# Starting a softmax's exponentials while the last row maxima of the same group are still being taken, and extra TensorE products ahead of some scores

### What is the reference?

```python
x = L0_attn_x
xn = _layernorm(x, axis=-1)
x = x + _L0_attn_ref(xn, ...) + _L0_ffn_ref(xn, ...)
# attention, after q, k (rotated) and v:
scores = jnp.einsum('bhtd,bhsd->bhts', q, k) / scale
scores = jnp.where(causal, scores, -jnp.inf)
probs = jax.nn.softmax(scores, axis=-1)
attn = jnp.einsum('bhts,bhsd->bhtd', probs, v)
# experts:
gout = xt @ Wg.T
topv, topi = jax.lax.top_k(gout, K)
w = jax.nn.softmax(topv, axis=-1)
h = jax.nn.silu(g) * v          # g, v: each expert's two up products
```

### Which lines change?

Group 0's units are ordered anew, so that the maxima of its first 512 queries are known after 12 units. They are turned and loaded on their own ("half 0"), the main loop starts after 14 instead of 18 pairs of group 0 and without pairs of group 1, and the second half of the maxima is turned at step 2. The columns of the query operand are laid out by halves of 512 queries. The number of score pairs at each step (`SCORES_COUNT`) is changed; after step 17 as many are done as before. A product of 256 columns whose result is overwritten is put ahead of the scores of pairs 10 to 17 of group 0 and 0 to 5 of group 1 (`KEEP_BUSY`). The prefix sum of the routing moves from GpSimd to one scan on VectorE. The scatters, the transposition of the combine weights, the loading of expert rows, the first expert visits and the second batch's q come at later steps. The diff, cut to its core:

```diff
--- before.py
+++ after.py
@@ -112,16 +112,21 @@
 MASKS = sum(HAS_DIAGONAL)
 
 S_UNITS = []
-for _w in range(2):
-    for _kind in ([[(4, 0, 512, 0)], [(5, 0, 512, 0)], [(6, 0, 512, 0)], [(7, 0, 512, 0)], [(3, 0, 512, 0)], [(7, 512, 512, 0)],
-                   [(0, 0, 128, 0), (2, 0, 384, 128)], [(4, 512, 128, 0), (6, 512, 384, 128)],
-                   [(1, 0, 256, 0), (5, 512, 256, 256)]]):
-        for _h in (2 + _w, _w):
-            S_UNITS.append([(_h,) + _u for _u in _kind])
+
+for _kinds in ([[(3, 0, 512, 0)], [(0, 0, 128, 0), (2, 0, 384, 128)], [(1, 0, 256, 0), (5, 512, 256, 256)]],
+               [[(4, 0, 512, 0)], [(5, 0, 512, 0)], [(6, 0, 512, 0)], [(7, 0, 512, 0)], [(7, 512, 512, 0)],
+                [(4, 512, 128, 0), (6, 512, 384, 128)]]):
+    for _w in range(2):
+        for _kind in _kinds:
+            for _h in (2 + _w, _w):
+                S_UNITS.append([(_h,) + _u for _u in _kind])
 assert len(S_UNITS) == UNITS
 PAIRS = UNITS // 2
 
-FIRST_LEAD, EXTRA_AT = 5, (14,)
+
+HALF_UNITS, HALF_TURN_AT, FIRST_PAIRS = 12, 6, 14
+HALF_EXPS = 5
+SCORES_COUNT = {0: 2, 1: 2, 2: 0, 3: 3, 4: 3, 5: 2, 7: 2, 9: 2, 15: 2, 17: 2}
 LAST_AT = NG * PAIRS
...
-VISIT_AT = {1: (4, 7, 9, 11, 15, 17)}
+VISIT_AT = {1: (7, 9, 11, 13, 15, 17)}
 for _n in range(2, 7):
     VISIT_AT[_n] = (2, 4, 7, 9, 11, 15, 17)
-FIRST_ROWS_AT = PAIRS + 2
+FIRST_ROWS_AT = PAIRS + 6
+ROWS_LOADED_AT = PAIRS + 1
+SECOND_HALF_AT = 2
 MAX_AT, OUT_AT = 13, {4: 1, 9: 0}
 
-Q1_MAKE_AT, Q1_PART_AT, Q1_ROUND_AT = {13: 0, 14: 1}, {16: 0, 18: 1, 20: 2}, {17: 0, 19: 1, 21: 2}
+Q1_MAKE_AT, Q1_PART_AT, Q1_ROUND_AT = {20: 0, 24: 1}, {28: 0, 32: 1, 36: 2}, {29: 0, 33: 1, 37: 2}
+
+STACK_AT = {GROUPS - 2: 6}
...
+        if q == SECOND_HALF_AT:
+            w.append(("half", 1))
...
-    todo = [(m, k) for m in range(1, NG) for k in range(PAIRS)]
-    at, todo = {None: todo[:FIRST_LEAD]}, todo[FIRST_LEAD:]
+    todo = [(0, k) for k in range(FIRST_PAIRS, PAIRS)] + [(m, k) for m in range(1, NG) for k in range(PAIRS)]
+    at = {}
     for q in range(LAST_AT):
-        n = 2 if q in EXTRA_AT else 1
+        n = SCORES_COUNT.get(q, 1)
         at[q], todo = todo[:n], todo[n:]
+    assert not todo
...
-RING = [("s", 0, u) for u in range(UNITS)] + [("max", 0)] + [("s", 1, u) for u in range(2 * FIRST_LEAD)]
+RING = [("s", 0, u) for u in range(2 * HALF_TURN_AT + 2)] + [("half", 0)]
+RING += [("s", 0, u) for u in range(2 * HALF_TURN_AT + 2, 2 * FIRST_PAIRS)]
...
-FIRST_RING, SECOND_RING, USUAL_RING, LAST_RING = (2, 3, 0, 1, 4, 5), (2, 3, 4, 6, 7), (2, 3, 4), (2, 3)
+
+FIRST_RING, SECOND_RING, THIRD_RING, USUAL_RING, LAST_RING = (2, 3, 0, 1, 4, 5), (2, 3, 4, 5), (2, 3, 4, 6), (2, 3, 4), (2, 3)
+SECOND_FROM, THIRD_FROM = RING_AT["s", 0, 20], RING_AT["half", 1]
...
-GATE_STEPS, ROUTE_STEPS, SHARE_STEPS = 9, 9, 5
-TAKE_V_AT, ROUTE_PE_AT, ROUTE_AT, SHARES_AT = 9, 7, 17, 27
+
+GATE_STEPS, ROUTE_STEPS, SHARE_STEPS = 11, 9, 5
+TAKE_V_AT, ROUTE_PE_AT, ROUTE_AT, SHARES_AT = 8, 8, 14, 1
...
-SCATTERS_FIRST = 12
-SCATTER_AT = {0: 1, 2: 1, 4: 1, 5: 2, 6: 2, 7: 2, 8: 2, 9: 2, 10: 2, 11: 2, 12: 2, 13: 1}
-COMB_BANK = (5, 0, 1, 5)
+SCATTERS_FIRST = 4
+SCATTER_AT = {1: 6, 3: 2, 4: 3, 5: 1, 6: 2, 7: 1, 8: 1, 9: 2, 10: 1, 11: 1, 12: 1, 13: 1, 14: 1, 15: 1, 16: 1, 17: 1, 18: 1, 19: 1}
+
+KEEP_BUSY, BUSY_COLUMNS = [(0, _k) for _k in range(10, PAIRS)] + [(1, _k) for _k in range(6)], 256
+COMB_AT = {6: 0, 7: 1, 8: 2, 9: 3}
...
+        def load_half(eng, x, z):
+
+            eng.wait_ge(mrow_done, x + 1)
+            for c in range(PARTS):
+                r = HALF * z + M_ROW + c
+                eng.dma_start(qs[r:r + 1, 0, T * x:T * (x + 1)], mrow[TB * z:TB * (z + 1), c, :]).then_inc(m_loaded, 16)
...
-            for m in (1, 2):
-                load_stack(m)
-            load_maxima(0, (0,))
+            load_stack(1)
+            load_half(sp, 0, 0)
+            load_stack(2)
             sp.wait_ge(owners_known, 1)
             for j in range(3):
                 load_expert(j)
+            load_half(sp, 1, 0)
...
-                if q == PAIRS - 2:
+                if q == ROWS_LOADED_AT:
...
-            first_one, second_one = gtmp[:, 1], gtmp[:, 2]
-            pool.wait_ge(ones_placed, 1)
-            link(pool.tensor_tensor(taken[:, 0], first_one, second_one, ALU.add))
-            at = 0
-            for reach in (1, 2, 4, 8):
-                pool.tensor_copy(taken[:, 1 - at, 0:reach, :], taken[:, at, 0:reach, :])
-                ins = pool.tensor_tensor(taken[:, 1 - at, reach:NTB, :], taken[:, at, reach:NTB, :],
-                                         taken[:, at, 0:NTB - reach, :], ALU.add)
-                at = 1 - at
-                link(ins)
-            link(pool.tensor_tensor(taken[:, 1], first_one, second_one, ALU.add))
-            pool.sem_inc(prefixed, 1)
...
-            act.wait_ge(mrow_done, 1)
-            for c in range(PARTS):
-                act.dma_start(qs[HALF + M_ROW + c:HALF + M_ROW + c + 1, 0, :], mrow[HPG // 2 * TB:HPG * TB, c, :])\
-                    .then_inc(m_loaded, 16)
-            for i in range(4):
-                keep_comb(i)
+                nc.scalar.copy(comb_t[:, 512 * i:512 * (i + 1)], down_bank[0:E, :]).then_inc(comb_kept, 1)
+
+            load_half(act, 0, 1)
...
+                if q == SECOND_HALF_AT + 1:
+                    load_half(act, 1, 1)
...
-                left = pt[:, :, :].rearrange("p s c -> p (s c)")[:, 512 * (r % 6):512 * (r % 6 + 1)] if m == 0 else junk[:, r % 5, :]
+                left = junk[:, r % 6, :]
...
+                if step == 11:
+                    dve.tensor_tensor(second_one, eq, col(4), ALU.is_equal).then_inc(ones_placed, 1)
+                    return 0
+                if step == 12:
+                    dve.wait_ge(ones_placed, 1)
+                    dve.wait_ge(tables_made, 1)
+                    return own_step(dve.tensor_tensor(taken[:, 1].rearrange("p e i -> p i e"), first_one, second_one, ALU.add))
+                dve.tensor_tensor_scan(taken[:, 0].rearrange("p e i -> p (e i)"), carry[:, :, :].rearrange("p e i -> p (e i)"),
...
+                                       taken[:, 1].rearrange("p e i -> p (e i)"), 0.0, ALU.mult, ALU.add).then_inc(prefixed, 1)
...
-            for u in range(UNITS):
+            for u in range(2 * FIRST_PAIRS):
                 if u < GATE_STEPS:
                     one = choose(3 + u, one)
-                if TAKE_V_AT <= u < TAKE_V_AT + 4:
+                if TAKE_V_AT <= u < TAKE_V_AT + B:
                     if u == TAKE_V_AT:
                         dve.wait_ge(cleared, 2)
-                    for b in range(B):
-                        ins = take_v(b, u - TAKE_V_AT)
-                    ins.then_inc(v_made, 1)
+                    take_v(u - TAKE_V_AT).then_inc(v_made, 1)
                 if ROUTE_AT <= u < ROUTE_AT + ROUTE_STEPS:
                     one = route(u - ROUTE_AT, one)
-                if SHARES_AT <= u < SHARES_AT + SHARE_STEPS:
-                    one = shares(1 + u - SHARES_AT, one)
                 score_unit(0, u)
-            group_maxima(0)
-            maxima_rows(0)
-            for k in range(FIRST_LEAD):
-                for u in (2 * k, 2 * k + 1):
-                    score_unit(1, u)
...
+                if (m, k) in KEEP_BUSY:
+                    pe.matmul(dst[0][:, 0:BUSY_COLUMNS], pkc("Wq"), xT[:, 0:BUSY_COLUMNS], start=True, stop=True)
...
+            def turn_half(x):
+                dst = ring_fill(("half", x))
+                if x:
+                    pe.wait_ge(mx_done, 1)
+                else:
+                    pe.wait_ge(r_free, RING_AT["s", 0, HALF_UNITS - 1] + 1)
+                pe.transpose(dst[0:HPG * TB // 2, 0:P], mx[:, 0, HPG * TB // 2 * x:HPG * TB // 2 * (x + 1)], ident).then_inc(r_full, 1)
...
                 if n + p == 0:
                     pe.wait_ge(minus_first, 16)
-                    pe.wait_ge(comb_kept, 3)
-                if p == 0:
-                    pe.wait_ge(m_loaded, 16 * 2 * PARTS * (n + 1))
+                    pe.wait_ge(r_free, max(RING_LAST[0], RING_LAST[1]) + 1)
+                    pe.wait_ge(m_loaded, 16 * 2 * PARTS)
+                if (n, p) == (0, HALF_EXPS):
+                    pe.wait_ge(m_loaded, 2 * 16 * 2 * PARTS)
+                if n and p == 0:
+                    pe.wait_ge(m_loaded, 16 * 2 * PARTS * (n + 2))
...
-            for k in range(PAIRS):
+            for k in range(FIRST_PAIRS):
...
+                if k == HALF_TURN_AT:
+                    turn_half(0)
...
```

More of the change, by code:

```diff
@@ L208 @@
         RING += [("s", _m, 2 * _k), ("s", _m, 2 * _k + 1)]
-    RING += [_w for _w in WORK[_q] if _w[0] in ("x", "out", "max", "q", "qr", "bias", "turn", "project")]
+    RING += [_w for _w in WORK[_q] if _w[0] in ("x", "out", "half", "max", "q", "qr", "bias", "turn", "project")]
 RING_AT = {_w: _i for _i, _w in enumerate(RING)}
 assert len(RING_AT) == len(RING)
-FIRST_RING, SECOND_RING, USUAL_RING, LAST_RING = (2, 3, 0, 1, 4, 5), (2, 3, 4, 6, 7), (2, 3, 4), (2, 3)
```

(113 more changed lines are left out.)

27 lines of the change are left out of this document (13 added, 14 removed).

### What does the profiler show before the change?

How to read it: one execution, slowest core, us unless ns; L and a number is a source line. 1 busy time by engine, 2 the same in 40 slices (tenths; PEclk the granted TensorE clock), 3 DMA queues, 4 the chain that set the end, 5 groups by cost and what they waited for, 6 DMA issues and landing times.

```text
span 355.2 us, 7816 instructions
## 1 busy us (share of the span) xinstructions
PE 292.1 (82%) x2315; PEld 143.1 (40%) x2315; DVE 288.1 (81%) x972; ACT 225.1 (63%) x499; POOL 181.0 (51%) x282
## 2 busy tenths in 40 slices
PE   0897432878767998999899989999998999889984
PEld 0462200322222553555355545455554555345332
DVE  2788899786999789989988999899989988703692
ACT  1564000356548677888787778877887788765770
POOL 9200307737772234875486548655766486642020
PEclk9995555557997899999999999999999999997999
DMA  8997331431127522544264336452634141006222
GB/s 246 244 176 207 94 107 43 107 92 47 54 60 212 149 70 63 171 129 121 63 192 132 105 81 185 118 149 65 184 117 137 53 132 59 19 19 179 66 59 59
DMA packets 39008, 40.54 MB, mean 114 GB/s; under 512 B 4949, under 2 KB 29013, under 8 KB 38839
## 3 DMA queue, kind: packets, MB, share of 16 engines
q1 hardware_dynamic: 36455, 35.29, 37.9%
q0 software_dynamic: 2272, 4.67, 4.0%
q10 hardware_dynamic: 240, 0.08, 0.3%
HBM read 27.61 MB, written 12.23 MB: 112 GB/s over the span
## 4 chain that ended last, share of the span: by engine, by line
PE 65%; DVE 15%; ACT 9%; issue 7%; DMA 1%; POOL 1%; DVEq 0%; ACTq 0%; POOLq 0%
PE bank L1301 16%; PE bank L1326 12%; PE bank L1260 11%; ACT pt L723 8%; PE bank L1226 8%; PE bank L1344 5%; DVE mx_a L853 4%; DVE junk L850 3%; PE bank L1311 2%; PE bank L1280 2%; DVE pt L850 1%; DMA xs<-in_x 1%; PE bank L1335 1%; PE bank L1385 1%; PE bank L1363 1%
## 5 line engine op out<-in xcount | busy, mean ns | idle before, releaser
L723 ACT ACTIVATE pt<-bank 128x512 f32<-128x512 f32 x288 | 156.3, 596 | 61.1 <-PE bank L1260 47.0
L850 DVE CUSTOM_DVE_ANT_0 junk<-bank,cn 128x128 f32<-128x128 f32 (+2 forms) x224 | 97.2, 486 | 6.4 <-PE bank L1226 4.7
L853 DVE TENSOR_REDUCE mx_a<-bank 128x1 f32<-128x512 f32 x128 | 82.3, 681 | 9.2 <-PE bank L1226 8.0
L1301 PE MATMUL bank<-pt,vt 128*32 128x512 f32 (+3 forms) x768 | 82.5, 520 | 2.5 <-ACT pt L723 1.2
L594 POOL TENSOR_SCALAR_AFFINE_SELECT pt<-pt 128x512 f32<-128x512 f32 x64 | 40.9, 651 | 70.6 <-ACT pt L723 70.0
L1226 PE MATMUL bank<-ks,qs 48*128 48x512 bf16 (+3 forms) x384 | 62.0, 364 | 17.8 <-DVE mx_a L853 11.3
L1260 PE MATMUL bank<-qs,ks 51*128 51x512 bf16 (+3 forms) x336 | 51.3, 344 | 18.0 <-ACT pt L723 16.8
L604 POOL TENSOR_TENSOR h_part<-th,wv 128x256 f32<-128x256 f32 x39 | 28.2, 724 | 36.8 <-ACT th L742 36.7
L1326 PE MATMUL bank<-xg_t,w_up 128*128 128x128 f32 x312 | 45.9, 291 | 0.0
L1260 PEld LDWEIGHTS bank<-qs,ks 51*128 51x128 bf16 x336 | 13.0, 94 | 77.6 <-ACT pt L723 65.3
L1326 PEld LDWEIGHTS bank<-xg_t,w_up 128*128 128x128 f32 x312 | 38.5, 194 | 10.1 <-issue 10.1
(11 more groups left out here) (147 smaller groups left out, 288.4 us busy)
## 6 DMA issues: line engine op xcount, KB each, us to landing
w_up<-in_wa SPq DMA_DIRECT2D x39, 258.0 KB
w_down<-in_wd SPq DMA_DIRECT2D x39, 128.0 KB
q_rows<-q_part SPq DMA_DIRECT2D x12, 256.0 KB, 4.5
qs<-q_rows SPq DMA_DIRECT2D x14, 192.0 KB
xg<-rows_by_expert SPq DMA_DIRECT2D x13, 193.5 KB, 3.3
rows_by_expert<-blank SPq DMA_DIRECT2D x3, 645.0 KB, 17.3
cn<-in_const SPq DMA_DIRECT2D x1, 1796.0 KB, 10.9
ks<-k_rows SPq DMA_DIRECT2D x14, 96.0 KB
```

The costliest lines, as they stand in the source:

```text
L723: nc.scalar.activation(pt[:, g % 4, at:at + 512], p_bank(n, u)[:, :], ACT.Exp).then_inc(exp_done, 1)
L850: ins = dve.tensor_tensor_reduce(left[:, c:c + w], src, cnc("mask")[:, 512 - w:512], 1.0, MASKED, ALU.add, ALU.max, dst)
L853: ins = dve.tensor_reduce(dst, src, AX_X, ALU.max)
L1301: mm = pe.matmul(o_bank[32 * h:32 * (h + 1), t0 - 512 * x:t0 - 512 * x + w], vt[:, n, j, :], pt[:, (n * STEPS + s) % 4, at:at + w], start= ...
```

### How long did it take before?

| | |
|---|---|
| median of 3 executions | 359.1 us (356.96 to 359.75) |
| the profiled execution, time / span | 356.95 us / 355.2 us |
| TensorE (PE) busy | 292.1 us, 82% |
| VectorE (DVE) busy | 288.1 us, 81% |
| ScalarE (ACT) busy | 225.1 us, 63% |
| GpSimd (POOL) busy | 181.0 us, 51% |
| mean granted clock of TensorE | 0.898 |

### What was expected?

VectorE alone was taken to set the pace until about 70 us, and TensorE the steady part. 13.8 us sooner for group 1, less 3.9 and 1, gave 9 us off: 359.1 to 350 us, range 342.0 to 357.0.

### Did it help?

New time over old: 1.0259, so slower.

| | before | changed |
|---|---|---|
| median | 359.43 us (4 runs, 356.96 to 361.08) | 370.51 us (4 runs, 366.92 to 374.33) |
| ratio to before, 95% interval | | 1.0259 (1.0194 to 1.0325) |
| profiled execution, time / span | 356.95 / 355.2 us | 374.33 / 372.4 us |
| PE busy | 292.1 us | 312.9 us |
| DVE busy | 288.1 us | 292.8 us |

The change makes the kernel 2.6% slower.

What follows compares the result with a forecast made beforehand.

Steps and rivals of the forecast that it cites:

- the fourteen products of 256 columns: Extra products before scores in groups 0 and 1: said to fall where TensorE has idle time, with no cost in the sum.
- The hope of a higher clock: Extra products might lift TensorE's granted clock from 0.50, winning some microseconds more, not counted in the sum.
- the steady part: Later stretch said to be TensorE's, busy 47.7 of 50 us; VectorE at 45.0, its gaps mostly taking the moved q work.
- The term of 7.7 us: VectorE's idle time from 50 to 105 us, the most that could go by starting exponentials of the first 512 queries early.
- The term of 6.1 us: VectorE's work for the second batch's q leaves the stretch up to 105 us, helping group 1 end its turn sooner.
- TensorE's 3.9 us for q: TensorE's work for the second batch's q, moved later and paid in the steady part: 3.9 us back.
- The 1 us for the second set of row operations: Splitting group 0's maxima costs VectorE a second set of row operations, about 1 us by estimate.
- The rival: Clock stays 0.50, products delay banks, moved work holds TensorE in groups 1 and 2: 361 us; slower by over 1%: 0.06.

### Why was the prediction wrong?

Forecast were 350 us, a gain of 9 us; measured were 370.51 us against 359.43, ratio 1.0259. It had the side wrong.

**The main cause, the extra products.** The prediction put the fourteen products of 256 columns at no cost, because they "fall where TensorE has idle time", and hoped for some microseconds by a higher clock. This is the step that failed most. Without them the changed kernel took 362.74 us, so they cost 7.8 of the 11.1 us by medians, or 1.5 of the 2.6% by the ratios (1.0259 and 1.0106), which is 5.5 of 9.3 us. A product (two records in the profile) takes 1.15 us at a granted clock of 0.50, and 14.8 us were spent on the fourteen. TensorE's idle time was real, but it was waiting for VectorE to free a bank, and the product writes to that same bank: it starts when the bank is free and pushes back the scores that VectorE needs next. At that clock a pair of units with its product took TensorE 1.70 us, while VectorE needs 1.2 to 1.4 us for a pair. VectorE, full from 50 to 58 us without products, worked 6.88 of these 8 us with them, and 14.37 instead of 16.64 us from 65 to 85 us, where exponentials queue behind products too.

The hope of a higher clock came true for 7 us only. The clock rose to 0.98 from 58 to 65 us, after TensorE had been busy 6.91 of 8 us; there a pair with its product took 1.22 us, and VectorE was busy 6.63 of 7 us, so four of the products cost little. It fell again after TensorE had waited 1.81 us for the last maxima of group 0, and the last six products ran at 0.50, as the first four had. The Trainium skill, "TensorE: Matmul & The Clock Gate", Part 1 (The HAM clock gate), says that "the default state is throttled, and activity releases the throttle". This trace fits that, but another does not: in the changed kernel with only the second batch's q at its old steps, which has the same products, TensorE was busy 14.51 of the 15 us from 50 to 65 and stayed at 0.50 until 86 us. Here the measurement decides: the products did not bring the higher clock reliably, and where they brought it, it paid back less than they cost.

Put alone into the kernel before, the same products changed nothing that could be measured (359.31 us, ratio 0.9984, interval 0.9932 to 1.0035). So their price belongs to the new schedule, which has fewer banks in the ring at that place, exponentials in TensorE's queue, and less other work on VectorE there; which of these counts most stays open.

**The second cause, the order of units, was not in the prediction at all.** The change reorders the units so that half of group 0's maxima are known early, but the list serves all eight groups. Without products and with the old order in groups 1 to 7 the time was 358.45 us instead of 362.74: 4.3 us by the medians, 0.9% or 3.3 us by the ratios (1.0013 and 1.0106). TensorE's wait ahead of scores from 170 to 305 us fell from 4.8 to 1.9 us. The prediction took the steady part for TensorE's, with VectorE at 45.0 of 50 us, and concluded that it had room; at 90% busy, it depends on the order of VectorE's work whether TensorE waits for it.

**The term of 7.7 us, idle time of VectorE that early exponentials would remove, was mostly wrong.** With both costs taken out (no products, old order in groups 1 to 7), exponentials did start at about 55 instead of 70 us, yet from 50 to 105 us VectorE was hardly busier than before. First the kernel before, then that one:

```profile
50.00:105.00 55.00, 37.33 (x224) 11.28 (x226) 47.33 (x160) 21.03 (x39) 34.73 (x40) 0.69 0.21 62
```

```profile
50.00:105.00 55.00, 38.03 (x256) 10.65 (x252) 48.18 (x164) 23.33 (x44) 35.41 (x41) 0.69 0.25 73
```

By these rows 0.85 us of idle time went, not 7.7. Between 62 and 80 us the idle time fell from 4.0 to 2.3 us, but from 93 to 105 us, where the granted clock was 0.72 instead of 1.00, it rose from 0.6 to 1.9 us. Counted only up to the turn of group 1's maxima, which came at 92.59 instead of 94.99 us, it fell from 7.3 to 4.6 us; that is the most that the early exponentials can be said to have won. I had called 7.7 the most that can go and then used it as what would go.

**The term of 6.1 us for the second batch's q was neutral**, as work that is only moved: without products the kernel took 362.50 us with q at its old steps and 362.74 with it late. The prediction let this work leave the stretch up to 105 us and so bring the end of group 1's turn forward. But in the kernel before VectorE does all of it from 97.3 us on, behind the turn of group 1's maxima at 94.99, and more than half of it behind 105 us, so it could not delay that turn. The reading was also short: the rows end at 113 us, and two additions of 0.68 us stand behind, which makes 7.5 us. TensorE's 3.9 us for q, which the prediction let come back later, were 5.8 us in the changed kernel, since half of it fell into a stretch of low clock. By the turns of the maxima the late q is 0.3 us ahead at group 2 and 1.2 us behind at group 3. The 1 us for the second set of row operations was about right: without products its five operations take 1.4 us.

**The halved maxima and the early exponentials themselves** bring no measurable gain: cleaned of both costs the ratio is 1.0013 (0.9965 to 1.0062). That kernel still has the moved scatters, expert visits, row loads and prefix sum, so a small gain and a small loss that cancel are not excluded. In its trace it is 2.8 us ahead at the turn of group 2's maxima, 1.3 us ahead at group 7's, and the last 50 us take it away: TensorE is at half clock from about 320 to 333 us there, against about 324 to 330 before. Whether that belongs to the change or to this one execution stays open.

**The rival** that was named (low clock, products that delay the banks, work moved later; 361 us) had the right first cause, and gave it far too small a price and chance. The products were never priced, though their length could be worked out from the row of the q products, which ran at a granted clock of 1.00: 3.9 us for four of 512 columns make 3.9 / 4 / 2 x 14 = 6.8 us for fourteen of 256, and twice that, 13.7 us, at 0.50. 14.8 us were measured.

### What carries over to other kernels?

Work that is put in to keep an engine busy is free only if nothing waits behind it: look at what ended the idle time that it is to fill. If it was a buffer coming free, and the filler needs that buffer or stands ahead of the instruction that does, its length is added to the loop between the two engines, and what of it the other engine cannot cover from work in hand is lost. When a list is reordered for the sake of one stage, see who else walks it, and give them the old one; and idle time in a stretch is a bound on a gain, not its size.

### What did the hardware show that was not expected?

TensorE's clock does not follow its work in a way that these traces would let one plan with. In the changed kernel it rose after 6.91 busy us of 8 and went from 0.98 back to 0.50 at about 65 us, behind a wait of 1.81 us. With q at its old steps the same products kept TensorE busy 14.51 of 15 us, and it did not rise. Falls are no more regular. Two kernels had the same wait of 2.01 us ahead of the turn of group 1's maxima, first the one without products, then the one with products and q early:

```profile
93.11 0.27 PE L1294 MATMUL bank<-cn,mx 128*32 128x128 f32 x1 [2.01 <-DVE mx L892]
```

```profile
102.10 0.27 PE L1294 MATMUL bank<-cn,mx 128*32 128x128 f32 x1 [2.01 <-DVE mx L892]
```

In the first the clock went from 1.00 to 0.50 between 94 and 95 us, in the second it was still 1.00 from 102 to 112 us. In the kernel before with the products the mean granted clock from 65 to 85 us was 0.67 against 0.51 without, with TensorE busy 17.06 against 16.26 us, and the time was still the same. The section "A second HAM failure mode: psum-queue depth-cycling" of the same page of the Trainium skill tells of a kernel that cycles through PSUM banks, idles briefly between its groups of products and swings between both clocks. These traces show such swings between the levels of 1.2 and 2.4 GHz (0.50 and 1.00) and such waits; that one comes from the other they do not show.
